# Token generation of a two-layer tower: high powers computed before the transpose, low powers stationary in the chunk products

### What does this kernel compute?

```python
dt = jnp.exp(log_dt)
A = -jnp.exp(inv_A_real) + 1j * A_imag
dtA = A * dt[:, None]
dA = (1.0 + dtA / 2) / (1.0 - dtA / 2)
C_term = C * B[None]                       # C is x, per image
log_dA = jnp.log(dA)
V = jnp.exp(log_dA[:, :, None] * jnp.arange(L))   # powers dA**l, L = 256
K = 2.0 * jnp.einsum('chn,hnl->chl', C_term, V).real
```

### What was edited?

- The table of high powers is completed by GpSimd in the layout with channels on partitions (`zh`), in two calls, and each power is then turned by TensorE and copied out (`e1` to `e7`); before, three were turned and GpSimd made the rest afterwards.
- The groups ahead of the chunks stand in another order; the table `start` and the copy that VectorE's low powers wait for come before the low tables. The clearing of `xT` moves from the start of GpSimd's work to behind the high powers, and `parity` to behind VectorE's products.
- GpSimd makes all eight cross products and the real product of chunk 2; VectorE makes the other seven.
- In the chunk products the 32 low powers are the stationary operand and 64 columns of products move; results lie as 32 x 64 blocks. They are copied out by ScalarE (`kx`), turned by TensorE in four blocks, and copied again before the store.
- Two weight groups (`w5`, `w6`) come before the last high powers, two (`w7`, `w8`) between chunks, twelve behind.

```diff
-PRE = ["c0", "c1", "c2", "c3", "low0", "w0", "start", "w1", "low1", "w2", "low2", "w3", "low3", "w4", "high5", "c4",
-       "high6", "z6", "c5", "high7", "z7", "c6", "c7"]
...
+PRE = ["c0", "c1", "c2", "w0", "w1", "w2", "w3", "w4", "start", "low0", "low1", "low2", "low3", "e1", "e2", "e4",
+       "c3", "e3", "c4", "c5", "c6", "c7", "w5", "w6", "e5", "e6", "e7"]
+CHUNK_NAMES = ["chunk0", "chunk1", "t0", "w7", "t1", "w8", "chunk2", "chunk3", "t2", "t3", "chunk4", "chunk5", "t4", "t5",
+               "chunk6", "chunk7", "t6", "t7"]
+POST = ["vec"] + [f"w{k}" for k in range(9, W_GROUPS)]
+POOL_PB = 2
...
+            def high_powers(a, n):
+
+                x, y = zh[:, 0:n], zh[:, a:a + n]
+                zr, zi = zh[:, a - 1, 0], zh[:, a - 1, 1]
+                t = pool_t[:, 0:n * 2 * TT * NS].rearrange("p (c a m) -> p c a m", c=2, a=n)
...
+                pl.tensor_tensor(whole(y), whole(x), zr.rearrange("p t n -> p (t n)").unsqueeze(1).unsqueeze(1)
+                                 .to_broadcast([P, n, 2, TT * NS]), ALU.mult)
+                pl.tensor_tensor(t[:, 0], part(x, 1), over(zi), ALU.mult)
+                link(pl.tensor_tensor(t[:, 1], part(x, 0), over(zi), ALU.mult))
+                pl.tensor_tensor(part(y, 0), part(y, 0), t[:, 0], ALU.subtract)
+                pl.tensor_tensor(part(y, 1), part(y, 1), t[:, 1], ALU.add).then_inc(e_made, 1)
...
-            pool.wait_ge(high_copied, 5)
-            high_powers(0)
+            pool.wait_ge(tables_made, len(TABLES))
+            high_powers(2, 1)
+            pool.wait_ge(e_made, 1)
+            high_powers(4, 3)
+            for u in range(STREAMS):
+                last = pl.memset(xT[u][:, :, :], 0.0)
+            last.then_inc(edges_made, 1)
+            for b in TURN:
+                pool.wait_ge(emptied[b], USED_E[b])
             for c in range(2):
                 pl.memset(cross[c][:, :, :, 0:1], 0.0)
-            for name in ("c5", "c6", "c7"):
-                b, v = pre(name)
-                pool.wait_ge(emptied[b], v)
-            cross_product(0)
-            cross_product(1)
-            high_powers(1)
-            for i in range(2, CHUNKS - 1):
+            for i in range(CHUNKS):
                 cross_product(i)
+                if i == POOL_PB:
+                    real_product(i)
...
+            def tokens_copied(i):
+                copy_out(kx[i % 2], *pre(i))
...
             def tokens_out(i):
...
-                copy_out(ks[i % 2], b, v)
+                copy_out(ks[i % 2], *pre(f"t{i}"))
...
-                for t in range(TB):
-                    for x, part in enumerate((pb[i % 2], cross[i % 2])):
-                        for h in range(2):
-                            tl = h * TB + t
-                            last = mm(banks[b][h * B * HI:(h + 1) * B * HI, t * LO:(t + 1) * LO],
-                                      part[:, tl].rearrange("p b a -> p (b a)"), qt[:, i * TC + tl, :],
-                                      start=(x == 0), stop=(x == 1))
+                pe.wait_ge(cross_made, i + 1)
+                for k in range(TC // 8):
+                    for h in range(2):
+                        c = (2 * k + h) * B * HI
+                        for x, part in enumerate((pb[i % 2], cross[i % 2])):
+                            for j in range(4):
+                                tl = h * TB + 4 * k + j
+                                last = mm(banks[b][j * LO:(j + 1) * LO, c:c + B * HI], qt[:, i * TC + tl, :],
+                                          part[:, tl].rearrange("p b a -> p (b a)"), start=(x == 0), stop=(x == 1))
                 last.then_inc(full[b], 1)
...
+            def tokens_turned(i):
+                b, v = pre(f"t{i}")
+                pe.wait_ge(emptied[b], v - 1)
+                for k in range(TC // 8):
+                    last = block_t(b, k, kx[i % 2][:, k * P:(k + 1) * P])
+                last.then_inc(full[b], 1)
```

More of the change, by code:

```diff
@@ L169 @@
 EARLY_W = 5
-PRE = ["c0", "c1", "c2", "c3", "low0", "w0", "start", "w1", "low1", "w2", "low2", "w3", "low3", "w4", "high5", "c4",
-       "high6", "z6", "c5", "high7", "z7", "c6", "c7"]
[L172 to L177, removed]
+PRE = ["c0", "c1", "c2", "w0", "w1", "w2", "w3", "w4", "start", "low0", "low1", "low2", "low3", "e1", "e2", "e4",
[3 more added lines that the diff above has]
+POST = ["vec"] + [f"w{k}" for k in range(9, W_GROUPS)]
+TABLES = ["low0", "start", "low1", "low2", "low3", "e1", "e2", "e4"]
+POOL_PB = 2
+DVE_PB = [i for i in range(CHUNKS) if i != POOL_PB]
+TURN, E_BANKS, OUT, LATE_BANK, TA_BANK, POST_TURN = (4, 5, 6), (4, 5), (0, 1), 6, 7, (2, 3)
 PRE_AT, USED_E = {}, None
@@ L182 @@
         _b = int(_name[3:])
-    elif _name in CHUNK_NAMES:
+    elif _name.startswith("chunk"):
         USED_E = USED_E or list(_used)
         _b = OUT[int(_name[5:]) % 2]
+    elif _name in CHUNK_NAMES and _name.startswith("t"):
+        _b = OUT[int(_name[1:]) % 2]
+    elif _name in CHUNK_NAMES:
+        _b = LATE_BANK
     elif _name in POST:
@@ L345, in mk_vit_tower @@
         q_started = sem("q_started")
-        high_copied = sem("high_copied")
         signs_made = sem("signs_made")
         e_made = sem("high_powers_made")
-        last_cross_made = sem("last_cross_product_made")
+        low_made = sem("low_powers_made")
         e_copied = sem("high_powers_copied")
@@ L353, in mk_vit_tower @@
         cross_made = sem("cross_products_made")
+        pool_pb_made = sem("real_products_by_pool_made")
+        edges_made = sem("edges_made")
         k_stored = [sem(f"k_stored{i}") for i in range(2)]
@@ L454, in mk_vit_tower @@
         c_nat = carve(1, B * TT * NS * 2).rearrange("p (b t n c) -> p b t n c", b=B, t=TT, c=2)
-        zn = carve(1, 8 * 2 * TT * NS).rearrange("p (k c t n) -> p k c t n", k=8, c=2, t=TT)
+        zn = carve(1, 5 * 2 * TT * NS).rearrange("p (k c t n) -> p k c t n", k=5, c=2, t=TT)
+        pool_t = carve(1, 3 * 2 * TT * NS)
         gap = carve(1, 4096)
         half_t = [gap[:, i * P:(i + 1) * P].rearrange("p (t n) -> p t n", t=TT) for i in range(8)]
+        zh = gap[:, 1536:1536 + (HI - 1) * 2 * TT * NS].rearrange("p (a c t n) -> p a c t n", a=HI - 1, c=2, t=TT)
         q01 = gap[:, 1024:1536].rearrange("p (l t) -> p l t", l=2)
@@ L461, in mk_vit_tower @@
         e1, e2 = (e_flat[:, i * T * HI:(i + 1) * T * HI].rearrange("p (t a) -> p t a", t=T) for i in range(2))
-        scratch = sb("scratch", [P, 2560])[:, :]
+        scratch = sb("scratch", [P, 2048])[:, :]
         pn = scratch[:, 0:LOW * 128].rearrange("p (k t n) -> p k t n", k=LOW, t=TT)
@@ L467, in mk_vit_tower @@
         tb = scratch[:, 1024:2048]
-        e_bank = [banks[b][:, 0:TC * HI].rearrange("p (t a) -> p t a", t=TC) for b in E_BANKS + (E2_BANK,)]
-        z_high = {6: [scratch[:, c * 256:(c + 1) * 256] for c in range(2)], 7: [k_in[c][:, 1, :] for c in range(2)]}
-        pool_t = [scratch[:, 512:896], scratch[:, 2048:2432]]
+        e_bank = [banks[b][:, 0:TC * HI].rearrange("p (t a) -> p t a", t=TC) for b in E_BANKS]
         signs = sb("signs", [P, 2])
@@ L477, in mk_vit_tower @@
         cross = [product_buffer(2 + i) for i in range(2)]
+        kx = [scratch[:, i * 512:(i + 1) * 512] for i in range(2)]
         ks = [out_sb[i][:, :, :].rearrange("p t d -> p (t d)") for i in range(2)]
@@ L531, in store_chunk @@
             def store_chunk(i):
-                b, v = pre(i)
+                b, v = pre(f"t{i}")
                 sp.wait_ge(emptied[b], v)
@@ L627, in _, with whole, part, over @@
             link(pl.memset(head_sel[:, 1, 1, :], 1.0))
-            for u in range(STREAMS):
-                link(pl.memset(xT[u][:, :, :], 0.0))
             pl.memset(neg_half[:, :], -0.5).then_inc(consts_made, 1)
[L632 to L649, removed]
+            def high_powers(a, n):
+                x, y = zh[:, 0:n], zh[:, a:a + n]
+                zr, zi = zh[:, a - 1, 0], zh[:, a - 1, 1]
+                t = pool_t[:, 0:n * 2 * TT * NS].rearrange("p (c a m) -> p c a m", c=2, a=n)
+                def whole(v):
+                    return v.rearrange("p a c t n -> p a c (t n)")
+                def part(v, c):
+                    return v[:, :, c].rearrange("p a t n -> p a (t n)")
+                def over(v):
+                    return v.rearrange("p t n -> p (t n)").unsqueeze(1).to_broadcast([P, n, TT * NS])
+                pl.tensor_tensor(whole(y), whole(x), zr.rearrange("p t n -> p (t n)").unsqueeze(1).unsqueeze(1)
[4 more added lines that the diff above has]
+                pl.tensor_tensor(part(y, 1), part(y, 1), t[:, 1], ALU.add).then_inc(e_made, 1)
             def cross_product(i):
@@ L660, in cross_product, with real_product @@
                   .then_inc(cross_made, 1)
-            pool.wait_ge(high_copied, 5)
-            high_powers(0)
+            def real_product(i):
+                b, v = pre(i - 2)
+                pool.wait_ge(full[b], v)
+                ts = slice(i * TC, (i + 1) * TC)
```

(133 more changed lines are left out.)

### What did one profiled run look like?

One profiled execution on the slowest core, in us unless ns is written; L12 is line 12 of the kernel. 1 busy time (PEld: TensorE's weight loads), 2 busy tenths in 40 slices (PEclk: granted clock), 3 DMA queues, 4 the chain that ended last, 5 costly groups with the idle time before them and its releaser, 6 DMA issues.

```text
span 620.7 us, 12329 instructions
## 1 busy us (share of the span) xinstructions
PE 552.9 (89%) x4597; PEld 440.2 (71%) x4597; DVE 406.5 (65%) x904; ACT 266.6 (43%) x593; POOL 211.7 (34%) x298
## 2 busy tenths in 40 slices
PE   4915997885889999999999999999999999977997
PEld 4815983664756877788678868876888687855876
DVE  6798542245868874977398649865975695577632
ACT  2634454432563644365245524551554255234320
POOL 3099703112463521452135222523242323043100
PEclk9968897997989999999999999999999999977999
DMA  8901241010000001000100010000000000000000
GB/s 252 265 3 35 55 87 19 0 18 1 1 6 15 1 1 35 0 3 1 39 2 1 2 35 1 2 1 17 2 1 1 18 1 1 2 17 2 1 18 17
DMA packets 29916, 15.12 MB, mean 24 GB/s; under 512 B 18536, under 2 KB 28448, under 8 KB 29856
## 3 DMA queue, kind: packets, MB, share of 16 engines
q1 hardware_dynamic: 29856, 14.30, 9.1%
HBM read 10.11 MB, written 4.19 MB: 23 GB/s over the span
## 4 chain that ended last, share of the span: by engine, by line
PE 62%; DVE 18%; ACT 7%; issue 6%; POOL 6%; DMA 1%; SPq 0%; DVEq 0%; ACTq 0%; POOLq 0%
PE bank L1527 17%; PE bank L1535 14%; PE bank L1709 6%; PE bank L1519 4%; PE bank L1554 3%; PE bank L1491 3%; PE bank L1742 3%; DVE arena L1280 2%; PE bank L1617 2%; PE bank L1431 2%; PE bank L1426 2%; POOL arena L656 2%; DVE arena L1307 2%; DVE arena L1299 2%; PE bank L1693 1%
## 5 line engine op out<-in xcount | busy, mean ns | idle before, releaser
L1527 PE MATMUL bank<-arena,weightsT 128*128 128x256 f32 x640 | 148.5, 384 | 0.7 <-ACT arena L785 0.7
L1535 PE MATMUL bank<-weightsT,arena 128*128 128x256 f32 x576 | 137.4, 389 | 4.1 <-DVE arena L1217 2.6
L1527 PEld LDWEIGHTS bank<-arena,weightsT 128*128 128x128 f32 x640 | 118.7, 190 | 23.3 <-issue 6.3
L1535 PEld LDWEIGHTS bank<-weightsT,arena 128*128 128x128 f32 x576 | 110.0, 194 | 24.4 <-issue 4.1
L727 POOL TENSOR_TENSOR arena<-arena,xT 128x512 f32<-128x512 f32 x40 | 46.6, 1191 | 101.0 <-DVE arena L1280 101.0
L1341 DVE COPY_PREDICATED arena<-above,bank 128x256 f32<-128x256 int32 x128 | 46.0, 438 | 29.1 <-ACT arena L1002 29.0
L1002 ACT ACTIVATE arena<-bank 128x256 f32<-128x256 f32 x128 | 38.7, 388 | 37.0 <-PE bank L1709 37.0
L1280 DVE SCALAR_TENSOR_TENSOR arena<-bank,vec,arena 128x256 f32<-128x256 f32 x80 | 33.6, 478 | 31.7 <-PE bank L1617 26.6
L1491 PE MATMUL bank<-arena 128*64 128x32 f32 x1024 | 34.8, 235 | 20.6 <-POOL arena L656 19.9
L686 POOL TENSOR_SCALAR shift<-meanvar 128x2 f32<-128x2 f32 x24 | 4.8, 202 | 136.2 <-DVE meanvar L1184 136.2
L1491 PEld LDWEIGHTS bank<-arena 128*64 128x64 f32 x1024 | 34.5, 153 | 21.1 <-issue 21.1
(11 more groups left out here) (199 smaller groups left out, 927.9 us busy)
## 6 DMA issues: line engine op xcount, KB each, us to landing
generated_tokens<-out_sb SPq DMA_DIRECT2D x16, 128.0 KB, 2.6
tokens_in<-generated_tokens SPq DMA_DIRECT2D x16, 128.0 KB, 2.9
out<-out_sb SPq DMA_DIRECT2D x8, 256.0 KB, 2.1
arena<-in_x SPq DMA_DIRECT2D x2, 512.0 KB, 4.9
arena<-in_L_attn_qkv_w SPq DMA_DIRECT2D x1, 768.0 KB, 8.3
arena<-in_L_ffn_w_gate SPq DMA_DIRECT2D x1, 768.0 KB, 8.7
arena<-in_L_ffn_w_up SPq DMA_DIRECT2D x1, 768.0 KB, 10.5
arena<-in_L_ffn_w_down SPq DMA_DIRECT2D x1, 768.0 KB, 9.9
```

Source lines behind the costliest of these rows:

```text
L1527: last = mm(bank2(b)[:, ft, :], w(name, kt, c0 + ft * P, P), x[:, kt, :], start=(kt == 0), stop=(kt == FT - 1))
L1535: last = mm(bank2(b)[:, tt, :], x(kt, tt), w(name, kt, 0, D), start=(kt == 0), stop=(kt == kts - 1))
```

### How long did it take before?

| | |
|---|---|
| median of 3 runs (lowest to highest) | 620.86 us (620.57 to 622.29) |
| the profiled execution, its span | 622.41 us, 620.7 us |
| busy: TensorE, VectorE, ScalarE, GpSimd | 552.9, 406.5, 266.6, 211.7 us |
| mean granted TensorE clock | 0.956 |
| TensorE in 35 to 45 us: busy, granted clock | 0.55 of 10 us, 0.50 |
| TensorE in 55 to 65 us: busy, granted clock | 4.34 of 10 us, 0.70 |
| first low power on VectorE | starts at 24.63 us, VectorE idle 2.87 us before it |
| chunk matmuls, in pairs of chunks | 44.45, 60.66, 70.76, 79.09 us; 9.56, 9.95, 7.66, 7.68 us long |

### Faster or slower?

Run time went down by 1.1%.

The changed kernel took 614.99 us (median of four runs, 611.73 to 616.45) against 620.72 us before (619.3 to 622.29): a ratio of 0.9888, 95% interval 0.9841 to 0.9935, which is about 7 us less (4 to 10); the medians are 5.7 us apart. It is faster beyond the interval, but by less than 2%. The range that was given, 603.5 to 613, does not hold it. In the experiments, five of the fifteen executions of kernels with the old chunk products took 628 to 634 us, and the times and ratios quoted leave these five out.

What follows compares the result with a forecast made beforehand. It took GpSimd to pace the chunks: last tokens at 73 to 80 us against 87.5, about 9.2 us more to the first normalization, taken at 86, 12.3 us earlier. Forecast 608.5 us, 8 times in 10 between 603.5 and 613.

Steps and rivals of the forecast that it cites:

- GpSimd's new course: GpSimd: high powers from about 21.4 us to near 30; first cross product at about 35.6 us, 5 us earlier.
- GpSimd's order paced the token stage: In the first 98.3 us, GpSimd paces the chunks; before, TensorE waited 19.9 us for its cross products.
- the price of a chunk: Chunk matmuls on TensorE: 128 records, 4.3 us before, would take 2.3 to 4.3 us.
- the first normalization: Its start on ScalarE, ending the stretch the change acts in: 82 to 89 us, taken as 86, 12.3 us earlier.
- should only shift: Everything from the first normalization on, after 98.3 us before the change, would only move in time; no size given.
- The strongest way to the other side: Chunks on TensorE: no overlap, half clock, about 7 us each, tokens near 95 us, about 625 us; no own chance.

### Why was the prediction wrong?

The main cause of the measured outcome: the token stage became 10.1 us shorter, because GpSimd makes all its high powers ahead of the products, and the layers behind it ran 4.1 us longer in the profiled pair, because more of their work met TensorE at the half clock. Matched matmul by matmul, the changed kernel's lead over the kernel before fell from 10.3 to 5.5 us across two stretches with a granted clock of 0.5. With matmuls added that keep TensorE busy in the idle stretches of the layers' first stage, its clock stayed at full there, and the lead stayed at 8.4 us through the stage. In all, the kernels with these matmuls took 604.68 and 614.52 us, 9.8 us apart, of which 1.5 us are a different wait at the return of the layers' loop; without, 614.99 and 620.72 us.

- **Right: GpSimd's new course.** The prediction had the high powers start at 21.4 us, end near 30 and the first cross product at 35.6; the trace has 21.48, 29.9 and 35.66 us. The 9 us of high powers that stood between the cross products are gone. (For the work on the high powers it took 2,944 elements a partition; the trace has 3,072, and nothing hangs on the difference.)
- **Right: that GpSimd's order paced the token stage.** With the chunk products put back to the old form, but the new high powers and the new order kept, and the chunks started at the full clock by 16 more matmuls, the kernel whose layers' first stage is kept busy took 604.95 us against 604.68 with the new products. So the new order and the high powers, which were not tried apart, carry the gain there. What the new chunk products add at an equally good clock was not measured.
- **Half right: the price of a chunk.** The prediction took 2.3 to 4.3 us for a chunk's 128 records (a record is a matmul with its weight load). At the full clock 127 records took 1.99 us, less than its lowest price; at the half clock 128 took 3.34. But TensorE stopped four times inside chunks, 2.2 us twice, 5.8 us in all, with 127 records between two stops and a packet of some 16.5 KB on the instruction queue 2.3 to 2.8 us before it went on. The reading that fits is that TensorE used up its instructions faster than the next ones came. With half of the matmuls left out no such stop remained, GpSimd no longer waited, and the first normalization, with which the layers start, came at 82.0 instead of 88.18 us (less matmul work is part of that). The supply was not changed by itself. The Trainium skill, page "Runtime: NRT & Kernel Launch", section "Instruction fetch mechanics", says that instructions are refilled in blocks of 256 and that crossing a block is "mostly hidden". The block agrees with the trace's 254 instructions between two stops; the hiding does not, with 5.8 us of stops here.
- **Off in size: the first normalization.** The prediction took 86 us out of 82 to 89; it came at 88.18. The last tokens were copied out at 78.2 us, late in the 73 to 80 that were given, and from there it was 9.9 us instead of 9.2. This is 2.2 us of a miss of some 6.
- **Wrong: that what follows the token stage "should only shift".** This is the step that failed. From the first normalization to the end the span had 522.4 us before and 526.5 after, with the same instructions in the same order. Behind an idle stretch of 5 us TensorE's granted clock is 0.5 in both; before, it was back at full some 4.2 us after the work resumed, after, it stayed at half for almost 12 us, and a second fall was longer too (7 us against 3). The lead of the changed kernel shrank from 10.3 to 5.5 us across the two. The prediction's sum had no term for this, though the profile before showed clocks of 0.50 and 0.70 where TensorE had little to do.
- **The strongest way to the other side did not come.** It had the four column groups not overlap and the clock stay at half, for 7 us a chunk and about 625 us (by its own terms, tokens out at 95 us and the first normalization 9.2 us later, nearer 627). The clock was at half in part of the chunks, but at the full clock 127 matmuls of 64 columns took 15.7 ns each, against 30 ns for the old ones with 32 columns (7.66 us for 256). A chunk of about 7 us exists, but with the old products: 6.9 us at the half clock.

Why the clock came back earlier in one case than in the other is not shown: both kernels had half-clock stretches behind idle time, which differed in length. The four executions of the changed kernel, from 611.73 to 616.45 us, had mean granted clocks of 0.953 to 0.961, the fastest the highest. The Trainium skill, page "TensorE: Matmul & The Clock Gate", section "Part 1: The HAM clock gate", says that the watch on TensorE's activity runs freely and does not start with the kernel, so that the same kernel meets it at another point in each run; the spread of these four agrees with it, and no run here sets that point.

### What carries over to other kernels?

A gain of 10 us ahead of a stage with idle stretches on TensorE is not safe until that stage's clock is looked at: compare granted clocks in windows at the same distance from the stage's start, and keep TensorE busy through the gaps, which in this stage was worth 7.0 us before the change and 11.5 us after it. When small matmuls become cheaper, count instructions too: here 127 records of matmul and weight load were used up in 2.0 us, and TensorE then stopped for up to 2.2 us. Before two variants are compared by their totals, look at TensorE's wait at the loop's return in each: here it differed by 1.3 us and more between kernels whose loops did the same work.

### What did the hardware show that was not expected?

- Stops inside a chain of matmuls that waits for nothing else: 0.7 to 2.2 us, 127 records or a multiple of about that apart, when a record takes 15.7 ns; none inside the chunks with records of 30 ns, in the kernel with half of the matmuls left out and in the one with the chunk products put back and started at the full clock.
- A loop's return cost TensorE a different wait in kernels that differ only ahead of the loop or in its first round: 1.04 us in the kernel before and 1.28 us in the changed one, 1.55 and 0.21 us in the same two with the matmuls that keep TensorE busy. With those matmuls and the chunk products put back to the old form there were two stops of 1.49 and 2.48 us, and 6.8 us were lost across them and the half clock behind. The instruction queue moved 32 packets where the wait was 0.21 us, none of them in the 130 us from 276 to 405 us, and 40 or 41 in the other four. So the wait seems to be one for instructions that are fetched again; what decides that was not tried by itself.
- TensorE can stay at the half clock while it works without a gap: with the chunk products put back to the old form, six chunks took 41.18 us in one execution, at 0.50 from 60 us on. In another kernel, with 16 matmuls more ahead of them that had the chunks enter at the full clock, they took 3.8 us each at full clock and up to 5.4 us where it fell.
